# Inverse roots of eight layer norms by one GpSimd power, and GpSimd's weight splitting moved and cut in pieces

### What does this kernel compute?

```python
sa, ca, ga, sb, cb, gb = silu(c) @ wmod                       # six vectors of 128; ga, gb pushed to |g| >= 0.25
h = layernorm(x) * (1 + ca) + sa                              # layernorm: (x - mean) / sqrt(var + 1e-5), no weights
x = x + ga * (softmax(causal(h Wq (h Wk)^T / sqrt(128))) @ (h Wv))
h = layernorm(x) * (1 + cb) + sb
w = top-2 of sigmoid(h gate_w^T + gate_bias), divided by their sum   # 8 experts
ffn = sum_e w_e * (gelu(h Wu_e^T + bu_e) Wd_e^T + bd_e) + 0.1 * shared expert   # F = 512; computed for all 8 experts
x = x + gb * ffn
```

### What does the change do?

ScalarE's logarithm and exponential and VectorE's three Newton steps are taken out for each of the eight norms. VectorE adds 1e-5 to the variance in place, behind the moments, and GpSimd raises it to the power -0.5. The powers of norms 0 to 2 stand ahead of GpSimd's copy of the mask, that of norm 3 between the mask and the gates. GpSimd's splitting of the weights begins when all four key groups are normalised on VectorE, and runs in four pieces of 256 columns for each expert, each piece waiting for the one before it. The powers of norms 4 to 7 stand behind pieces (2, 3), (3, 2), (4, 1) and (5, 0), given as (expert, piece). ScalarE runs one exponential on a constant at its start.

```diff
 ROUTE_STEPS = (1, 2, 1, 0, 0, 0, 0, 0, 0)
+ROOT_AFTER = ((2, 3), (3, 2), (4, 1), (5, 0))
...
+    PARTS = 4
+    PART = 2 * F // PARTS
...
-                    sync.wait_ge(w_ready, s - RAW + 1)
+                    sync.wait_ge(w_ready, PARTS * (s - RAW + 1))
...
+            def root(norm):
+                tiles = norm_tiles(norm)
+                if norm == 0:
+                    pool.wait_ge(half_ready, 1)
+                pool.wait_ge(moments_ready, norm + 1)
+                nc.gpsimd.tensor_tensor(ln_work[:, norm, RSTD, 0:tiles], moments[:, norm, 0:tiles, 1],
+                                        minus_half[:, 0:tiles], ALU.pow).then_inc(root_ready, 1)
...
             pool.dma_start(mask_sb[:, :], mask).then_inc(mask_in, 16)
+            root(0)
+            root(1)
+            root(2)
             pool.wait_ge(mask_in, 16)
             nc.gpsimd.tensor_copy(mask_r[:, :], mask_sb[:, :]).then_inc(mask_ready, 1)
...
+            root(3)
             gates()
 
             def split_expert(s):
                 pool.wait_ge(raw_in[s % RAW], 16 * (s // RAW + 1))
                 if s >= SPLIT:
                     pool.wait_ge(down_done, s - SPLIT + 1)
-                nc.gpsimd.tensor_copy(w_hi[:, s % SPLIT, :], raw[:, s % RAW, :]).then_inc(w_hi_done, 1)
-                pool.wait_ge(w_hi_done, s + 1)
-                nc.gpsimd.tensor_tensor(w_lo[:, s % SPLIT, :], raw[:, s % RAW, :], w_hi[:, s % SPLIT, :].bitcast(F32),
-                                        ALU.subtract).then_inc(w_ready, 1)
-
+                for part in range(PARTS):
+                    at = slice(part * PART, (part + 1) * PART)
+                    nc.gpsimd.tensor_copy(w_hi[:, s % SPLIT, at], raw[:, s % RAW, at]).then_inc(w_hi_done, 1)
+                    pool.wait_ge(w_hi_done, PARTS * s + part + 1)
+                    nc.gpsimd.tensor_tensor(w_lo[:, s % SPLIT, at], raw[:, s % RAW, at],
+                                            w_hi[:, s % SPLIT, at].bitcast(F32), ALU.subtract).then_inc(w_ready, 1)
+                    pool.wait_ge(w_ready, PARTS * s + part + 1)
+                    if (s, part) in ROOT_AFTER:
+                        root(GROUPS + ROOT_AFTER.index((s, part)))
+
+            pool.wait_ge(xn_dve, GROUPS)
             for s in range(2):
                 split_expert(s)
...
-            def inverse_root(norm):
-
-                tiles = norm_tiles(norm)
-                log, guess = ln_work[:, norm, LOG, 0:tiles], ln_work[:, norm, GUESS, 0:tiles]
-                act.wait_ge(moments_ready, norm + 1)
-                nc.scalar.activation(log, moments[:, norm, 0:tiles, 1], ACT.Ln, bias=eps[:, :]).then_inc(act_step, 1)
-                act.wait_ge(act_step, own_step.next())
-                nc.scalar.activation(guess, log, ACT.Exp, scale=-0.5).then_inc(guess_ready, 1)
+            act.wait_ge(half_ready, 1)
+            nc.scalar.activation(table_sink[:, :], minus_half[:, 0:1], ACT.Exp)
...
-                last.then_inc(moments_ready, 1)
-
-            def newton(norm, step):
-                ...
+                count_of["moments", norm] = signal(last)
+                wait_own("moments", norm)
+                variance = moments[:, norm, 0:norm_tiles(norm), 1]
+                nc.vector.tensor_scalar(variance, variance, LN_EPS, None, ALU.add).then_inc(moments_ready, 1)
 
             def mean_shift(norm):
                 tiles = norm_tiles(norm)
-                wait_own("newton", norm, 3)
+                dve.wait_ge(root_ready, norm + 1)
```

More of the change, by code:

```diff
@@ L62 @@
 SCALAR_STEPS = """
-    silu_exp:0 guess:0 guess:1 norm_act:0 mods_out:0 norm_act:1 guess:2 xT_out:0 guess:3 xT_out:1 norm_act:2
+    silu_exp:0 norm_act:0 mods_out:0 norm_act:1 xT_out:0 xT_out:1 norm_act:2
     norm_act:3 exp:0 xT_out:2 xT_out:3 pT_out:0 oT:0 exp:1 exp:2 pT_out:1 pT_out:2 exp:3 exp:4 exp:5 pT_out:3
-    exp:6 pT_out:4 guess:4 pT_out:5 oT:1 pT_out:6 exp:7 exp:8 guess:5 exp:9 pT_out:7 oT:2 pT_out:8 pT_out:9
-    guess:6 h2:0 oT:3 h2:1 h2:2 guess:7 h2:3
+    exp:6 pT_out:4 pT_out:5 oT:1 pT_out:6 exp:7 exp:8 exp:9 pT_out:7 oT:2 pT_out:8 pT_out:9 h2:0 oT:3 h2:1 h2:2 h2:3
 """
 VECTOR_STEPS = """
[L70 to L73, removed]
+    stats:0 stats:1 stats:2 silu:0 stats:3 stats:4 moments:0 stats:5 stats:6 stats:7 silu:1
+    stats:8 stats:9 silu:2 stats:10 moments:1 stats:11 shift:0 stats:12 mods:0 stats:13 shift:1 norm_dve:0 stats:14 moments:2 score_w:0 norm_dve:1 stats:15 moments:3
+    q_bias:0 shift:2 value_g:0 q_out:0 q_out:1 shift:3
     norm_dve:2 norm_dve:3 max:0 row:0 max:1 q_out:2 row_sum:0 max:2 neg_max:1 row_sum:1 max:3 max:4 q_out:3
[L75 to L78, removed]
+    row_inv:0 max:5 max:6 neg_max:2 row_inv:1 x1:0 stats2:0 max:7 moments2:0 max:8 max:9 x1:1 neg_max:3 stats2:1 row_sum:2 moments2:1 xn2:0 row_inv:2 row_sum:3
+    xn2:1 x1:2 stats2:2 moments2:2 h2_hi:0 row_inv:3 h2_lo:0 h2_hi:1 xn2:2 x1:3
+    stats2:3 logits:0 moments2:3 h2_lo:1 logits:1 logits:2 xn2:3 h2_hi:2 h2_hi:3
     h2_lo:2 h2_lo:3 logits:3
@@ L144, in adaln_attention_moe @@
         ident_r = sb("ident_r", [P, P], F32R)
-        eps = sb("eps", [P, 1])
+        minus_half = sb("minus_half", [P, TPG])
+        table_sink = sb("table_sink", [P, 1])
         mask_sb = sb("mask_sb", [P, GROUP])
@@ L169, in adaln_attention_moe @@
         moments = sb("moments", [P, NORMS, TPG, 2])
-        ln_work = sb("ln_work", [P, NORMS, 5, TPG])
-        LOG, GUESS, WORK, RSTD, SHIFT = range(5)
+        ln_work = sb("ln_work", [P, NORMS, 2, TPG])
+        RSTD, SHIFT = range(2)
         queries = sb("queries", [P, OWN])
@@ L220, in adaln_attention_moe @@
         raw_in = [sem(f"raw_in{n}") for n in range(RAW)]
-        ident_ready, mask_ready, pool_step = sem("ident_ready"), sem("mask_ready"), sem("pool_step")
+        half_ready, ident_ready, mask_ready, pool_step = sem("half_ready"), sem("ident_ready"), sem("mask_ready"), sem("pool_step")
         dve_step, act_step, route_step = sem("dve_step"), sem("act_step"), sem("route_step")
@@ L229, in adaln_attention_moe @@
         row_mm, row_ready = sem("row_mm"), sem("row_ready")
-        moments_ready, guess_ready, rstd_ready = sem("moments_ready"), sem("guess_ready"), sem("rstd_ready")
+        moments_ready, root_ready, rstd_ready = sem("moments_ready"), sem("root_ready"), sem("rstd_ready")
         xn_act, xn_dve, xT_mm, xT_ready = sem("xn_act"), sem("xn_dve"), sem("xT_mm"), sem("xT_ready")
@@ L304, in chained @@
                 pool.wait_ge(pool_step, own_step.next())
-            nc.gpsimd.memset(eps[:, :], LN_EPS)
+            nc.gpsimd.memset(minus_half[:, :], -0.5).then_inc(half_ready, 1)
             chained(nc.gpsimd.memset(ident[:, :], 0.0))
@@ L509, in up @@
             def up(u, at=slice(0, OWN)):
-                pe.wait_ge(w_ready, u + 1)
+                pe.wait_ge(w_ready, PARTS * (u + 1))
                 if u == 0:
@@ L646, in _ @@
                                          scale=-1.0).then_inc(silu_exp, 1)
[L647 to L650, removed]
                 elif step == "mods_out":
@@ L807, in normalise_keys @@
             def normalise_keys(g):
-                wait_own("newton", g, 3)
+                dve.wait_ge(root_ready, g + 1)
                 for t in range(ON_ACT, TPG):
@@ L817, in normalise_tile @@
                     dve.wait_ge(h2T_dve_mm, p - 1)
-                wait_own("newton", GROUPS + p, 3)
+                dve.wait_ge(root_ready, GROUPS + p + 1)
                 normalise(GROUPS + p, 0, xn2[:, p % 2, :], x1[:, tile_cols(p)]).then_inc(xn2_ready, 1)
@@ L963, in _ @@
                     take_moments(GROUPS + n)
-                elif step in ("newton1", "newton2", "newton3"):
-                    newton(n, int(step[-1]))
                 elif step == "shift":
```

### Where does the old version spend its time?

The page is one execution under the profiler, slowest core; times in us unless marked ns, Lnnn a source line. Parts: engine busy times, 40 slices in busy tenths (PEclk is TensorE's granted clock), DMA queues, the critical chain, the costliest instruction groups (busy, mean ns, idle before and its releaser), DMA issues.

```text
span 118.2 us, 2099 instructions; the slowest of 8 cores (114.7 to 118.2 us)
## 1 busy us (share of the span) xinstructions
PE 96.8 (82%) x459; PEld 76.8 (65%) x459; DVE 84.5 (72%) x218; ACT 67.4 (57%) x138; POOL 49.9 (42%) x48
## 2 busy tenths in 40 slices
PE   0006893889999999959899998999997999999680
PEld 0006772257669789939688885778885888888470
DVE  0257779942475289775409999999837999989992
ACT  0334653183338949343179967392959898989000
POOL 5200589759999999000000075000003627096600
PEclk9999999999999999995557999999999999999999
DMA  1999930550434450000000000001894000000002
GB/s 27 208 261 314 329 139 3 175 177 3 144 93 143 161 177 0 8 0 0 0 0 0 0 0 3 8 0 40 188 310 178 0 0 6 0 0 6 0 0 89
DMA packets 4076, 9.42 MB, mean 80 GB/s; under 512 B 600, under 2 KB 1112, under 8 KB 4064
## 3 DMA queue, kind: packets, MB, share of 16 engines
q1 hardware_dynamic: 3472, 8.41, 23.2%
q0 software_dynamic: 160, 0.52, 1.5%
q10 hardware_dynamic: 432, 0.36, 1.3%
HBM read 9.01 MB, written 0.28 MB: 79 GB/s over the span
## 4 chain that ended last, share of the span: by engine, by line
PE 56%; DVE 16%; issue 11%; DMA 7%; ACT 5%; SPq 1%; DVEq 1%; ACTq 0%
PE bank L383 14%; PE bank L385 12%; PE bank L384 12%; PE bank L469 8%; DMA xn<-keys 7%; PE bank L378 5%; DVE ln_work L792 4%; DVE a_lo L921 4%; PE bank L485 2%; ACT probs L679 2%; PE bank L506 2%; DVE xn L936 1%; DVE pick L881 1%; SPq L279 1%; ACT xn L615 1%
## 5 line engine op out<-in xcount | busy, mean ns | idle before, releaser
L921 DVE TENSOR_TENSOR a_lo<-probs,a_hi 128x512 fp32r<-128x512 f32 x36 | 28.4, 818 | 0.3
L679 ACT ACTIVATE probs<-bank,cols_sb 128x512 f32<-128x512 f32 x36 | 24.1, 689 | 7.3 <-PE bank L385 4.8
L362 POOL TENSOR_TENSOR xn<-xn 128x512 f32<-128x512 f32 x6 | 10.9, 1824 | 26.1 <-DVE xn L936 25.8
L345 POOL TENSOR_TENSOR w_lo<-raw,w_hi 128x1024 fp32r<-128x1024 f32 x9 | 21.3, 2364 | 1.3
L343 POOL CAST w_hi<-raw 128x1024 fp32r<-128x1024 f32 x9 | 9.6, 1070 | 21.6 <-PE bank L385 21.5
L383 PE MATMUL bank<-a_hi,w_hi 128*128 128x512 f32 (+1 forms) x40 | 15.3, 382 | 2.5 <-DVE a_lo L921 1.6
L383 PE MATMUL bank<-h_hi,w_hi 128*128 128x512 f32 (+1 forms) x40 | 16.7, 417 | 0.3 <-ACT probs L679 0.3
L384 PE MATMUL bank<-h_lo,w_hi 128*128 128x512 f32 (+1 forms) x40 | 16.2, 404 | 0.0
L385 PE MATMUL bank<-h_hi,w_lo 128*128 128x512 f32 (+1 forms) x40 | 16.2, 404 | 0.0
L913 DVE CAST a_hi<-probs 128x512 fp32r<-128x512 f32 x18 | 11.2, 625 | 6.6 <-ACT probs L679 6.6
L384 PE MATMUL bank<-a_lo,w_hi 128*128 128x512 f32 (+1 forms) x40 | 14.8, 370 | 0.0
(11 more groups left out here) (119 smaller groups left out, 159.2 us busy)
## 6 DMA issues: line engine op xcount, KB each, us to landing
raw<-experts SPq DMA_DIRECT2D x9, 512.0 KB, 3.9
probsT<-route_scratch SPq DMA_DIRECT2D x8, 256.0 KB, 7.4
xn<-keys SPq DMA_DIRECT2D x4, 256.0 KB, 6.4
wmod_sb<-wmod POOLq DMA_DIRECT2D x1, 256.0 KB, 8.0
x_own<-own SPq DMA_DIRECT2D x1, 256.0 KB, 9.6
mask_sb<-mask POOLq DMA_DIRECT2D x1, 256.0 KB, 8.7
out<-xT SPq DMA_DIRECT2D x2, 128.0 KB, 1.8
wqkv_sb<-wqkv ACTq DMA_DIRECT2D x1, 192.0 KB, 7.3
```

The lines of the kernel that those rows point to most:

```text
L345: nc.gpsimd.tensor_tensor(w_lo[:, s % SPLIT, :], raw[:, s % RAW, :], w_hi[:, s % SPLIT, :].bitcast(F32), ALU.subtract).then_inc(w_ready, 1)
L362: nc.gpsimd.tensor_tensor(acc[:, :], acc[:, :], yw[:, u % 2, :], ALU.add).then_inc(acc_ready, 1)
L679: nc.scalar.activation(a_sb[:, u % 2, at], bank[UP_BANK[f]][:, :], ACT.Gelu, bias=cols_sb[:, COL_BU + u * FC + f:COL_BU + u * FC + f + 1]) ...
L921: nc.vector.tensor_tensor(a_lo[:, u % 2, at], a_sb[:, u % 2, at], a_hi[:, u % 2, at].bitcast(F32), ALU.subtract).then_inc(a_lo_done, 1)
```

### How fast was the old version?

| | us |
|---|---|
| median of 3 runs | 119.71 (119.02 to 120.38) |
| span of the profiled execution, slowest core | 118.2 |
| spans of the 8 cores | 114.7 to 118.2 |
| TensorE busy | 96.8 |
| VectorE busy | 84.5 |
| ScalarE busy | 67.4 |
| GpSimd busy | 49.9 |
| GpSimd's 9 casts to w_hi, mean of one | 1.07 |
| GpSimd's 9 subtractions to w_lo, mean of one | 2.36 |

### What happened to the run time?

Change in run time: +1.7%.

The kernel after takes 121.50 us (121.31 to 121.81, 3 runs) against 119.71 us: a ratio of 1.017, 95% interval 1.010 to 1.024. By the medians it is slower by 1.8 us; the interval leaves open whether that is more than 2%, not that it is slower.

What follows compares the result with a forecast made beforehand. The prediction took a chain of small VectorE steps held up by GpSimd as the bound, and summed 2.6 + 1.8 - 1.0 = 3.4 us gained, from 119.7 to 116.3 us, range 113.9 to 119.3 us.

Steps and rivals of the forecast that it cites:

- What bounds it is a chain of small VectorE steps that GpSimd holds up.: Before attention and the second norm: VectorE steps usually 0.15 us last up to 2.28 us beside GpSimd's 2.34 us subtraction.
- I keep 2.6 us: Up to attention: removing both front collisions gains 4.2 us, of which 2.6 us stays after the gates' delay.
- I count 1.8 us: Middle, before the experts: shorter collisions, and no logarithm, exponential or Newton steps in norm 6's chain, gain 1.8 us.
- Pieces of about 1.35 us: GpSimd's weight splitting: pieces of about 1.35 us make some 5.4 us for each expert instead of 3.5.
- near 66 us: End of GpSimd's weight splitting, inside the first two experts, instead of at 47 us.
- 1.0 us of loss in the experts: First two experts: late splitting collides with full VectorE, costing 1.0 us after what the ninth expert's pieces give back.
- usual 0.82: First two experts: usual time in us of a VectorE chain step, against 2.88 us in one collision.
- The way to the other side: First two experts: every VectorE subtraction collides, late splitting costs 6 us, time 122 us; slower by over 1% had chance 0.11.
- The other way: GpSimd's powers: one takes 2 us or more for its few columns, ending slower; slower by over 1% had chance 0.11.

### Why was the prediction wrong?

The prediction was 116.3 us (113.9 to 119.3), with a chance of 0.11 for slower; the kernel takes 121.5 us, ratio 1.017.

The main cause is the cutting of GpSimd's weight splitting in four pieces for each expert. GpSimd makes a high and a low half of every expert's weights by a cast and a subtraction, and in the kernel after it does so one quarter at a time. A quarter took 1.40 us (0.40 and 0.72 of work, the rest waits between them), so an expert took 5.6 us where a whole one takes 3.5, and the backlog was paid for twice. First, the powers of the second norms stood in that queue, and VectorE waited 2.87, 1.79 and 2.52 us for them. Second, the splitting ran on to 81 us, inside the experts, and held VectorE's subtractions there, for which TensorE waited. With the powers placed earlier in the queue, VectorE's last instruction ended 3.0 us earlier than in the kernel after; with the splitting of the last three experts left out, 3.1 us earlier (a part of it a cost that the kernel before had too, as its ninth expert was split there as well); with both, 6.3 us earlier, and the kernel took 115.21 us, ratio 0.965 to the kernel before. With whole experts in place of pieces it took 119.20 us, ratio 0.999, and the median core 116.1 us, as before the change, against 118.7 with pieces.

Point by point:

- "What bounds it is a chain of small VectorE steps that GpSimd holds up." Right. With only the start of the splitting delayed in the kernel before, the second attended tile came 4.6 us earlier. The Trainium skill, GPSIMD Engine Reference, Specifications, says that GpSimd shares its SBUF interfaces with VectorE and contends with VectorE instructions that have two SBUF inputs or run in a 2-port mode. The traces agree: small steps of two SBUF inputs took up to 2.28 us beside a subtraction on GpSimd, while one with an input from PSUM took its usual 0.34 us beside another such subtraction (43.04 us, kernel before).
- "I keep 2.6 us" of the front, with the gates delayed behind a power. Right, a little small: 3.2 us on the median core (42.1 to 38.9 us for the second attended tile). The delay of the gates is in the trace, as 2.81 us of VectorE waiting; the kernel before with a late start alone, whose gates wait for no power, won 4.6 us, so the delay cost some 1.4 us, where the prediction had taken off 1.6. It did not count that the addition to the own rows would queue too (1.1 to 2.4 us of VectorE waiting). That seems to have cost little: without this wait, with whole experts, the second tile came no sooner (39.6 us).
- "I count 1.8 us" in the middle, from shorter collisions and from logarithm, exponential and Newton steps gone from the chain. This is the step that failed. It took a power to cost only its own time, and its own time is indeed short: 0.55 us for one column, 1.0 us for four. But an instruction put into a list of 1.4 us pieces also costs the backlog ahead of it. The moments of the second attended tile were ready at 41.07 us and the power started at 44.86 us. Instead of winning 1.8 us more, the middle gave back all that the front had won: the last attended tile was normalised at 54.8 us against 54.6.
- "Pieces of about 1.35 us", an end of the splitting "near 66 us", and 1.0 us of loss in the experts. The piece was right (1.40 us); the end and the loss were not. Experts 0 to 7 were done at 73.6 us and the ninth at 80.9 us, because the list also holds the powers and their handshakes and because VectorE slows GpSimd's pieces in turn (0.72 to 1.10 us for a subtraction). The loss from VectorE's first cast for the experts (a_hi) to the first weighed expert was 2.6 us (29.5 against 26.9 us), not 1.0. The "usual 0.82" us of a subtraction there is the mean of all 36, the held ones included; one that was not held took 0.69.
- The way to the other side that it named, VectorE's subtractions in the first two experts all colliding, so that the late splitting costs 6 us and the time is 122 us, is half of what happened: many did collide, at 2.6 us in all. That its 122 us lies so near the measured 121.5 is luck, as the other half, the queued powers, was not in it; and by the prediction's own terms it should have read 121.3 (119.7 - 2.6 - 1.8 + 6). The other way, a power of 2 us or more, did not occur.

The sum as it should have stood, on the median core: 3.2 gained at the front, 3.4 lost in the middle, where the powers queued, 2.6 lost in the experts, some 2.8 us slower (113.7 to 116.4 at VectorE's end). The time, which the slowest core sets, rose by 1.8 us: the eight cores of the kernel before lay 3.5 us apart (114.7 to 118.2), those of the kernel after 2.3 (117.4 to 119.7).

### What carries over to other kernels?

Before a short step on a critical chain is moved to another engine, add up the work that stands ahead of it in that engine's list at the moment its input is ready: that backlog, not the step's own time, is its price. Cutting long instructions in pieces shortens each collision but lowers the engine's rate (here an expert took 5.6 us instead of 3.5), so look at where the work will end and with what it will then run side by side. And where two engines hold each other up, moving one of them only picks other victims: in the kernel before, a later start of the splitting won 4.6 us early, and by the time the experts began the kernel was 2.0 us behind.

### What did the runs show of the hardware?

- A GpSimd instruction has a fixed part that counts in small pieces. The cast took 0.40 us for 256 columns and 1.04 for 1024, the two-input subtraction 0.72 and 2.36 us: by straight lines through these, about 0.19 and 0.17 us fixed, and 0.83 and 2.1 ns for each column (estimates from these four durations). The Trainium skill, GPSIMD Engine Reference, Elementwise — side-by-side cycle accounting, has about 2.6 cycles of a 1.2 GHz clock for an element of a two-input operation, which gives an estimate of 2.2 ns for a column; the trace agrees.
- The holding up goes both ways. Beside VectorE's subtractions in the experts a 256-column cast on GpSimd took up to 0.92 us instead of 0.40 on the slowest core; with the powers placed earlier, one took 2.98 us.
- A step on VectorE that runs beside a GpSimd subtraction can last to its end: one of 0.15 us, begun at 17.36 us in the kernel before, ended at 19.64, the subtraction at 19.62.
- A power on GpSimd took 1.00 to 1.04 us for 128x4 and 0.55 to 0.58 us for 128x1.
